# Block 0's attention placed in the last steps of the middle stage, with the last two transposes of x3 on TensorE

**Profile.** One profiled execution on the slowest core, in us unless ns is written; L12 is line 12 of the kernel. 1 busy time (PEld: TensorE's weight loads), 2 busy tenths in 40 slices (PEclk: granted clock), 3 DMA queues, 4 the chain that ended last, 5 costly groups with the idle time before them and its releaser, 6 DMA issues.

```text
span 2574.2 us, 57014 instructions; the slowest of 8 cores (2543.5 to 2574.2 us)
## 1 busy us (share of the span) xinstructions
PE 2061.2 (80%) x21714; PEld 1231.7 (48%) x21828; DVE 1585.8 (62%) x2029; ACT 1241.0 (48%) x1725; POOL 456.6 (18%) x455
## 2 busy tenths in 40 slices
PE   4998767877877777674888888944899999999997
PEld 3443345655655555543555555622344444444443
DVE  4898967777777677543666666522555545545552
ACT  5889756667666666422444443401333333333331
POOL 0012013113122123103444444410000000000000
PEclk8999978788878778776899999976999999999998
DMA  8786445455454455768778777763122121121111
GB/s 211 180 203 172 83 141 142 129 148 147 149 146 129 131 144 141 157 187 230 213 230 235 244 227 220 219 168 134 33 62 62 42 68 56 42 72 52 34 41 41
DMA packets 281094, 351.70 MB, mean 137 GB/s; under 512 B 205952, under 2 KB 207360, under 8 KB 273664
## 3 DMA queue, kind: packets, MB, share of 16 engines
q1 hardware_dynamic: 241120, 168.66, 24.3%
q0 software_dynamic: 32800, 129.06, 18.7%
q10 hardware_dynamic: 6912, 50.33, 5.6%
HBM read 264.89 MB, written 86.32 MB: 136 GB/s over the span
## 4 chain that ended last, share of the span: by engine, by line
PE 42%; DVE 28%; issue 13%; ACT 9%; DMA 4%; SPq 3%; DVEq 1%; ACTq 0%; POOL 0%; POOLq 0%
PE banks L2006 9%; PE banks L1993 9%; DVE cv_sb L547 6%; PE banks L916 6%; PE banks L940 4%; PE banks L1548 4%; DVE rb_sb L803 3%; DVE vo_sb L1701 2%; DVE gl_sb L1711 1%; DVE h_sb L2171 1%; SPq L1500 1%; DMA x3f_sb<-x_sb 1%; ACT g_sb L2074 1%; PE banks L1008 1%; ACT e_sb L786 1%
## 5 line engine op out<-in xcount | busy, mean ns | idle before, releaser
L1993 PE MATMUL banks<-tg_sb,xqT_sb 128*128 128x512 fp8e4 x1024 | 244.2, 382 | 27.7 <-ACT g_sb L2074 27.7
L1993 PE MATMUL banks<-tu_sb,xqT_sb 128*128 128x512 fp8e4 x1024 | 241.9, 379 | 0.0
L547 DVE SCALAR_TENSOR_TENSOR cv_sb<-pre_sb,convs_sb,cv_sb 128x2048 f32<-128x2048 f32 x96 | 225.7, 2351 | 17.8 <-ACT cv_sb L461 8.4
L2006 PE MATMUL banks<-td_sb,hT_sb 128*128 128x512 fp8e4 x1024 | 228.2, 382 | 7.2 <-DMA hT_sb<-h_sb 7.2
L2171 DVE SCALAR_TENSOR_TENSOR h_sb<-banks,xs_sb,g_sb 128x512 bf16<-128x512 f32 x128 | 94.6, 749 | 191.6 <-ACT g_sb L2074 134.0
L865 POOL TENSOR_TENSOR es_sb<-e_sb,c_strict_sb 128x2048 f32<-128x2048 f32 x16 | 72.1, 4504 | 597.0 <-ACT rk_sb L790 597.0
L2074 ACT ACTIVATE g_sb<-banks,xs_sb 128x512 bf16<-128x512 f32 x128 | 84.8, 685 | 182.0 <-PE banks L1993 138.5
L1993 PEld LDWEIGHTS banks<-tg_sb,xqT_sb 128*128 128x128 bf16 x1024 | 97.5, 98 | 148.5 <-issue 39.7
L2006 PEld LDWEIGHTS banks<-td_sb,hT_sb 128*128 128x128 bf16 x1024 | 100.0, 98 | 126.8 <-issue 10.8
L940 PE MATMUL banks<-gw_sb,xnb_sb 128*128 128x512 bf16 x449 | 146.9, 483 | 16.4 <-issue 9.1
L1993 PEld LDWEIGHTS banks<-tu_sb,xqT_sb 128*128 128x128 bf16 x1024 | 100.3, 98 | 120.9 <-issue 0.3
(11 more groups left out here) (290 smaller groups left out, 4279.7 us busy)
## 6 DMA issues: line engine op xcount, KB each, us to landing
wf_sb<-wg ACTq DMA_DIRECT2D x16, 1024.0 KB, 5.2
wf_sb<-wu ACTq DMA_DIRECT2D x16, 1024.0 KB, 5.4
wf_sb<-wd ACTq DMA_DIRECT2D x16, 1024.0 KB, 5.7
wr_sb<-wg POOLq DMA_DIRECT2D x32, 512.0 KB, 7.1
wr_sb<-wu POOLq DMA_DIRECT2D x32, 512.0 KB, 6.6
wr_sb<-wd POOLq DMA_DIRECT2D x32, 512.0 KB, 6.4
xt_sb<-xtok SPq DMA_DIRECT2D x16, 512.0 KB, 4.8
xt_sb<-ffw POOLq DMA_DIRECT2D x16, 512.0 KB, 5.8
```

Of the source, the lines that this page charges most:

```text
L547: V.scalar_tensor_tensor(cv, pre[:, i:i + T], convs_t[:, jj * 4 + i:jj * 4 + i + 1], cv, OP.mult, OP.add).then_inc(*ve.done("cv", jj))
L1993: mm = T_.matmul(pb[bank], xqT_t[c % 2][:, k * 128:(k + 1) * 128], t[:, o:o + 512], start=(k == 0), stop=(k == NCH - 1))
L2006: mm = T_.matmul(pb[4 + half], hT_t[:, k * 128:(k + 1) * 128], td_t[:, o:o + 512], start=(k == 0), stop=(k == 31))
```

**Timings so far.**

| what | value |
|---|---|
| median of 3 runs | 2577.4 us (2574.43 to 2579.28) |
| the profiled execution, slowest core (core 2) | span 2574.2 us |
| other cores of that execution | 2543.5 to 2567.5 us |
| TensorE busy | 2061.2 us, 80% of the span |
| VectorE busy | 1585.8 us, 62% |
| ScalarE busy | 1241.0 us, 48% |
| 1680 to 1720 us of the span: TensorE busy, granted clock | 16.71 us of 40, 0.77 |
| 1720 to 1764 us: the same | 9.47 us of 44, 0.62 |
| 1764 to 1785 us: the same | 7.84 us of 21, 0.50 |
| 1828 to 1870 us (feed-forward): the same | 40.83 us of 42, 0.96 |

**Computes.**

```python
x = _layernorm(x + _L0_attn_ref(x, ...))       # gated delta rule, o_proj, out_proj
x = _layernorm(x + _L0_ffn_ref(x, weight))     # Hadamard, 4-bit activations, ternary weight
x = _layernorm(x + _L1_attn_ref(x, ...))       # this x is x3
x = _layernorm(x + _L1_ffn_ref(x, ...))
# in _L1_attn_ref (softmax over |i - j| <= 128):
q = x @ Wq + bq; k = x @ Wk + bk; v = x @ Wv + bv
return _local_attention(q, k, v)
# in _L1_ffn_ref (8-bit activations, ternary weights, 1024 -> 4096 -> 1024):
gate = jax.nn.silu(_bitlinear(x, w_gate))
up = _bitlinear(x, w_up)
return _bitlinear(gate * up, w_down)
```

**Modification.** Five things. The transposes of x3 of blocks 14 and 15 are eight TensorE transposes and one ScalarE copy in place of a DMA. The first keys, values, query and mask are loaded in step 16 of the middle stage, and the gate weights wait until block 0's x3 has landed; a second set is loaded in step 17. The scores, softmax and transposed probabilities of block 0 are done in step 17, its values, residual, norm and quantization in step 18, in PSUM banks 2 and 3. The tiles of the last stage lie over tiles of the middle stage that are free early, with the up weights in two tiles of 2 MB; gate and up weights are loaded in turn, a megabyte each, with no wait for the last ternary product. TensorE, VectorE and ScalarE enter the last stage without the wait for all engines. The diff, cut:

```diff
@@ -1482,11 +1482,12 @@
                 Y.dma_start(out=s_q1[:, c, :, :], in_=ts_t).then_inc(*st_q1[c % 2].done(c))
             if 0 <= d < NT:
                 Y.wait_ge(*ve("x3", d))
-                if d >= 1:
+                if 1 <= d < NT - 2:
                     Y.wait_ge(*pe("T", d - 1))
                     Y.wait_ge(*st_x3f[(d - 1) % 2](d - 1))
-                Y.dma_start_transpose(out=x3f_t.rearrange("p (k t) -> p k t", k=8),
-                                      in_=x3_t).then_inc(*ld_x3f[d % 2].done(d))
+                if d < NT - 2:
+                    Y.dma_start_transpose(out=x3f_t.rearrange("p (k t) -> p k t", k=8),
+                                          in_=x3_t).then_inc(*ld_x3f[d % 2].done(d))
                 Y.dma_start(out=s_x3[:, d, :], in_=x3_t).then_inc(*st_x3[d % 2].done(d))
...
             if 0 <= d < NT:
-                Y.wait_ge(*ld_x3f[d % 2](d))
+                Y.wait_ge(*(ac("x3f", d) if d >= NT - 2 else ld_x3f[d % 2](d)))
                 Y.dma_start(out=s_x3f[:, d, :, :], in_=x3f_t).then_inc(*st_x3f[d % 2].done(d))
                 Y.wait_ge(*ve("vs", d))
                 Y.dma_start(out=s_v1[:, d, :], in_=vs_t).then_inc(*st_v1[d % 2].done(d))
...
+            if s == NT:
+                first_loads(Y)
+            if s == NT + 1:
+                second_loads(Y)
...
+            if b == NT - 1:
+                T_.wait_ge(*ac("y0", NT - 1, 1))
+                score_products(T_, 0)
...
+            if d >= NT - 2:
+                T_.wait_ge(*ve("x3", d))
+                T_.wait_ge(*(ac("x3f", d - 1) if d == NT - 1 else ac("x2f", NT - 1)))
+                transposes(0, x3_t, ("X3", d))
+                if d == NT - 1:
+                    first_values(T_)
+                T_.wait_ge(*ac("x3f", d))
             if 0 <= d < NT:
-                T_.wait_ge(*ld_x3f[d % 2](d))
+                if d < NT - 2:
+                    T_.wait_ge(*ld_x3f[d % 2](d))
...
+            if b == NT - 1:
+                prob_transposes(T_, 0)
             if 0 <= d < NT:
                 T_.wait_ge(*ve("vs", d))
...
+            if d >= NT - 2:
+                S.wait_ge(*pe("X3", d))
+                S.wait_ge(*pe("T", d - 1))
+                S.wait_ge(*st_x3f[(d - 1) % 2](d - 1))
+                S.activation(x3f_t, pbb[0], AF.Copy).then_inc(*ac.done("x3f", d))
...
+            if b == NT - 1:
+                first_exp(S)
...
                 if d:
                     V.wait_ge(*st_x3[(d - 1) % 2](d - 1))
-                    V.wait_ge(*ld_x3f[(d - 1) % 2](d - 1))
+                    V.wait_ge(*(pe("X3", d - 1) if d - 1 >= NT - 2 else ld_x3f[(d - 1) % 2](d - 1)))
                 V.tensor_scalar(x3_t, r3_t, mv3_t[:, 0:1], rs3_t,
                                 OP.subtract, OP.mult).then_inc(*ve.done("x3", d))
+                if d == NT - 1:
+                    probs_out(V, 0)
+                    attn_out(V, 0)
...
+                if d == NT - 1:
+                    first_norm(V)
+            if b == NT - 1:
+                first_softmax(V)
             if 0 <= a < NT:
                 r2 = r2_t[a % 2]
                 V.wait_ge(*ldr[a % 2](a))
...
+    over_opw = Shelf(R0, R0 + 32768)
+    tg_t = over_opw("tg", 8 * 4096, F8)
+    over_outw = Shelf(R0 + 32768, R0 + 49152)
+    over_on_gl = Shelf(R0 + 114688, R0 + 131072)
+    tu_t = (over_outw("tu0", 8 * 2048, F8), over_on_gl("tu1", 8 * 2048, F8))
...
+    def tiles_free(E):
+
+        E.wait_ge(*PE["mb"]("OP", NT - 1, 1))
+        E.wait_ge(*VE["mb"]("o2", NT - 1))
+        E.wait_ge(*AC["mb"]("osq", NT - 1, 1))
+        E.wait_ge(*AC["mb"]("w8", len(W_TERN) - 1))
+        E.wait_ge(*PE["mb"]("OU", NT - 1, 1))
+        for i in range(NW8):
+            E.wait_ge(*stw8[i].end())
+
+    def first_loads(Y):
+
         Y.wait_ge(*PE["mb"]("OP", NT - 1, 1))
         Y.wait_ge(*VE["mb"]("o2", NT - 1))
         Y.wait_ge(*AC["mb"]("osq", NT - 1, 1))
...
         for kc in range(2):
-            load_key(kc)
-        load_query(0)
+            load_key(Y, kc)
+        tiles_free(Y)
+        load_query(Y, 0)
+        Y.dma_start(out=mask_t, in_=d_mask).then_inc(*ld_mask.done())
+
+    def second_loads(Y):
+
+        Y.wait_ge(*VE["mb"]("x2", NT - 1))
+        load_key(Y, 2)
+        load_query(Y, 1)
+
...
-        def weights(w, t, d, n):
-            t3 = t.rearrange("p (k o) -> p k o", k=8)[:, :, n * 1024:(n + 1) * 1024]
+        def weights(w, t, d, n, m):
+            t3 = t.rearrange("p (k o) -> p k o", k=8)[:, :, m * 1024:(m + 1) * 1024]
             d3 = d.rearrange("p (k o) -> p k o", k=8)[:, :, n * 1024:(n + 1) * 1024]
             G.dma_start(out=t3, in_=d3).then_inc(*wat[w][n].done())
 
         for i in range(NW8):
             G.wait_ge(*stw8[i].end())
         G.wait_ge(*PE["mb"]("OP", NT - 1, 1))
-        for n in range(4):
-            weights("g", tg_t, s_tg, n)
-        G.wait_ge(*PE["mb"]("F", NT - 1, 1))
-        for n in range(4):
-            weights("u", tu_t, s_tu, n)
+        G.wait_ge(*VE["mb"]("o2", NT - 1))
+        G.wait_ge(*ld_x3c[0](0))
+        weights("g", tg_t, s_tg, 0, 0)
+        G.wait_ge(*PE["mb"]("OU", NT - 1, 1))
+        weights("u", tu_t[0], s_tu, 0, 0)
+        for n in range(1, 4):
+            weights("g", tg_t, s_tg, n, n)
+            weights("u", tu_t[n // 2], s_tu, n, n % 2)
         G.wait_ge(*PE["mb"]("T", NT - 1))
         G.dma_start(out=td_t, in_=s_td).then_inc(*wat["d"][0].done())
         for c in range(NT):
...
+    def score_bank(a):
+
+        return 6 if a else 2
+
+    def probs_bank(a):
+
+        return 7 if a else 3
+
+    def values_bank(a, half):
+
+        return (4 if a else 2) + half
+
+    def score_products(T_, a):
+        pe = PE["at"]
+        kcs, ms = near(a)
+        bank = pb[score_bank(a)]
+        T_.wait_ge(*ld_q[a % 2](a))
+        for kc in kcs:
+            T_.wait_ge(*ld_k[kc % 4](kc))
+        for ik, kc in enumerate(kcs):
+            for k in range(NCH):
+                mm = T_.matmul(bank[:, ik * 128:(ik + 1) * 128],
+                               qb_t[a % 2][:, k * 128:(k + 1) * 128],
+                               kr_t[kc % 4][:, k * 128:(k + 1) * 128],
+                               start=(k == 0), stop=(k == NCH - 1))
+        for k in range(NCH):
+            mm = T_.matmul(bank[:, 384:386], kr_t[a % 4][:, k * 128:(k + 1) * 128],
+                           c_t[:, 2 * k:2 * k + 2], start=(k == 0), stop=(k == NCH - 1))
+        mm.then_inc(*pe.done("SC", a))
+
+    def prob_transposes(T_, a):
+        pe, ac = PE["at"], AC["at"]
+        kcs, ms = near(a)
+        T_.wait_ge(*ac("ex", a))
+        for ik in range(len(kcs)):
+            mm = T_.transpose(pbb[probs_bank(a)][:, ik * 128:(ik + 1) * 128],
+                              p_t[:, ik * 128:(ik + 1) * 128], idb)
+        mm.then_inc(*pe.done("PT", a))
+
+    def value_products(T_, a, half):
+        pe = PE["at"]
+        kcs, ms = near(a)
+        for ik, kc in enumerate(kcs):
+            mm = T_.matmul(pb[values_bank(a, half)], pT_t[:, ik * 128:(ik + 1) * 128],
+                           vr_t[kc % 4][:, half * 512:(half + 1) * 512],
+                           start=(ik == 0), stop=(ik == len(kcs) - 1))
+        mm.then_inc(*pe.done("AV", a, half))
+
+    def first_values(T_):
+
+        T_.wait_ge(*VE["at"]("pT", 0))
+        for kc in near(0)[0]:
+            T_.wait_ge(*ld_v[kc % 4](kc))
+        for half in range(2):
+            value_products(T_, 0, half)
+
     def at_tensor(T_):
...
-        stage_over(T_, "mb")
...
+            if a == 1:
+                T_.wait_ge(*VE["mb"]("u3", NT - 1))
+            T_.wait_ge(*ac("xqT", a - 1))
+            score_products(T_, a)
...
+                        wt = t[:, k * 4096 + n * 512:k * 4096 + n * 512 + 512]
+                    else:
+                        o = k * 2048 + n % 4 * 512
+                        wt = t[n // 4][:, o:o + 512]
+                    mm = T_.matmul(pb[bank], xqT_t[c % 2][:, k * 128:(k + 1) * 128], wt,
                                    start=(k == 0), stop=(k == NCH - 1))
                 mm.then_inc(*pe.done("GU", w, c, n))
...
+
+        T_.wait_ge(*ve("r4", 0))
+        quantized_transposes(T_, 0)
+        for s in range(NT + 1):
             a, d = s + 1, s - 1
             if a < NT:
...
+    def first_exp(S):
+
+        tiles_free(S)
+        exp_scores(S, 0)
+
     def at_act(S):
         pe, ve, ac = PE["at"], VE["at"], AC["at"]
-        stage_over(S, "mb")
...
+    def probs_out(V, a):
+        pe, ve, ac = PE["at"], VE["at"], AC["at"]
+        W = 128 * len(near(a)[0])
+        V.wait_ge(*pe("PT", a))
+        if a:
+            V.wait_ge(*pe("AV", a - 1, 1))
+        V.tensor_copy(pT_t[:, 0:W], pbb[probs_bank(a)][:, 0:W]).then_inc(*ve.done("pT", a))
+        V.wait_ge(*ac("ex", a))
+        V.reciprocal(sm_t[:, 2:3], sm_t[:, 1:2]).then_inc(*ve.done("rsum", a))
+
+    def attn_out(V, a):
+        pe, ve = PE["at"], VE["at"]
+        x4 = x4_t[a % 3]
+        V.wait_ge(*ld_x3c[a % 2](a))
```

(201 more changed lines are left out.)

141 lines of the change are left out of this document (14 added, 127 removed).

**Outcome.** The kernel now needs 2.6% less time.

The changed kernel took 2514.9 us (median; 2512.64 to 2516.58), against 2578.3 us for the kernel before in the same comparison: ratio 0.974, 95% interval 0.969 to 0.979. The time forecast was 2521 us, between 2509 and 2535. The profiled execution has a span of 2512.9 us on its slowest core, now core 5. Most readings are therefore of one stretch of the trace: from the start of block 14's ternary product to the first gate product.

A forecast was written before the change was run, and what follows sets the result against it. The prediction took one chain of dependent steps, not any engine's work, as the bound: 24 (transposes) + 34 (gap) - 5 (costs) = 53 us, about 55 with the clock, giving 2521 us, between 2509 and 2535.

The forecast's parts named there:

- The bound: Drain and into the last stage: one chain of dependent steps, no engine's work, sets the time; TensorE mostly waits.
- The transposes: Blocks 14 and 15: DMA transposes of x3, 13.75 and 15.52 us, become TensorE transposes and copies; 24 us go.
- The gap behind the query product: Block 15's query product to first gate product: 42.7 us become about 8, so 34 us go.
- block 0's scores ahead of block 15's Hadamard product: In TensorE's order, these scores wait for their loads; a cost of 3 us.
- The 2 us charged for the softmax and the values: Block 0's softmax and values sit between steps of the chain; a cost of 2 us.
- priced it at 2 us: TensorE idles less and keeps its clock: some more gain, taking the sum from 53 to about 55 us.
- The weights did not bind: Eight 1 MB pieces take some 33 us from about 1681; first gate product near 1725 needs only the first of each.
- The feared 10 to 15 us of late loads: Early loads or stores land as late as the query's 16.36 us; TensorE waits in order, losing 10 to 15 us.
- The way to the slower side: Last stage: lower TensorE clock, or new tile layout adding 4 us to each of 16 steps; 2585 us; slower 0.03.
- 5 of costs: Charged against the gain: 3 us for block 0's scores waiting for loads, 2 us for its softmax and values.

**Why the forecast of a faster kernel was right, and which terms were off.**

**The main cause.** The kernel is faster because a chain of waits at the border of two stages, and not any engine's work, was cut: from the start of block 14's ternary product to the first gate product the median core took 105.5 us before and 50.9 us after, 54.7 us less, out of the 62.5 to 63.4 us by which the whole kernel moved. The runs split it into three parts. With the transposes of x3 (the layer's normalized input) of the last two blocks alone moved from a DMA to TensorE the stretch took 86.3 us (19.2 us less). With the early loads on top, but block 0's attention still behind the drain, the last two steps of the middle stage, it took 67.6 us (18.7 us less again). With the attention in the drain's gaps too it took 50.9 us (the last 16.8 us). The middle part also holds the new order of the weights, the new places of the tiles and the dropped wait for all engines, which no run took apart. The trace of the kernel before puts most of it on the load: on its slowest core 5.2 us passed from the end of block 15's query product to the issue of the query's load, and 16.36 us in the load itself. The early loads alone, with neither of the other two parts, brought 22.2 us, so the parts add only roughly.

**The bound was read rightly.** The prediction said that dependent steps set this stretch while TensorE mostly waits. TensorE's busy time hardly moved (2061.2 us before, 2071.2 us after), and the whole gain is idle time.

**The transposes were oversized for most cores.** The prediction took 29.3 us of DMA transposes from the chain, 5 us for their replacement, 24 us net. Alone they brought 19.2 us on the median core, and put back into the changed kernel they cost 19.2 us. The failing step was to take both durations from one core, the slowest: its pair took 29.3 us, and over the eight cores the pair took 23.4 to 29.3 us, median 25.3. With the transposes alone moved, the query product ended 22.1 us earlier on the median core, and 2.5 us of that came back in the loads behind it. Against the slowest core before (70.5 us into the stretch, 43.8 to 44.3 us with the transposes moved) it is some 26.5 us, 2.0 us of them in faster value products, so for that core the 24 us were right.

**The gap behind the query product was sized rightly.** 42.7 us were to become about 8; on the profiled cores it was 8.4 us, a gain of 34.4 us where 34 were forecast. On the median core it went from 39.7 to 8.4 us. With the attention put back behind the query product the gap was 20.3 us where no store stood in its way, so some 19 us of the old gap were loads and stores and their waits, and 12 us the attention's steps. The 16.8 us that the early attention brought in all are these 12 us, some 3 us of waits for a store that stood ahead of the late attention on VectorE (its gap was up to 25.4 us, median 23.5), and 1.5 us in the drain.

**One cost was right for the slowest cores only, and one was none.** For block 0's scores ahead of block 15's Hadamard product 3 us were charged. TensorE takes its products in the order of the program, and on four cores it did stand before the query's load: 0.8, 3.2, 4.1 and 4.2 us; the other four lost next to nothing. With the scores moved behind block 14's x3 transposes, the ternary products were 20.2 us apart on every core, and the stretch took at most 51.0 us where it had taken up to 54.9. The Trainium skill (PSUM — Partial Sum Buffer, "Engine vs sequencer instructions") says that matmuls start and complete in program order; by that rule the wait falls on whatever stands behind the blocked product, and the run with the scores moved agrees. The 2 us charged for the softmax and the values were wrong in sign. With the attention inside, the query product ended 42.1 to 42.4 us into the stretch on the four cores that waited under 0.7 us for the query; without it, at 43.8 to 44.4 us. The value product of block 15 took 4.3 us at a granted clock of 0.84 on the changed kernel's slowest core, and 5.6 us at 0.64 in the kernel with the transposes alone. The clock over the drain was 0.93 in place of 0.76, so filling the gaps gave time back to the products between them. The prediction had named this and priced it at 2 us; on the slowest cores the two value products went from 5.47 and 5.73 us to 3.61 and 4.31, 3.3 us, of which 2.0 us came with the transposes alone.

**The weights did not bind**, as forecast: no gate product waited for them. Their time was undersized all the same: the pieces of 1 MB landed in a median of 20.9 and 25.0 us in place of 16.0 and 13.8, and all eight took 41 us from the first issue (1682.9 to 1724.1 us), where 33 were forecast, and were there 1.5 us before the first gate product. The feared 10 to 15 us of late loads did not come, and holding the weights back was not the reason: without that hold the weights were issued half a microsecond behind the query, the query still landed within 5.3 us and the stretch took 53.5 us. A query issued behind the weights was not tried.

**The way to the slower side did not open.** From the first gate product to the end it took 788.2 us before and 787.2 us after, so neither the new places of the tiles nor a lower clock cost the last stage anything.

**Why 2521 and not 2515.** On the two slowest cores the stretch shrank by 58.5 us, not 55, and the rest of the span by 2.8 us. The first is 24.2 us up to the query product's end, against 19 (24 less 5 of costs) in the prediction, and 34.4 behind it, against 34: the clock that came back and the softmax that cost nothing. The 0.8 us ahead of the stretch, which the change does not touch, is within what cores differ by; what else moved the whole kernel's median was not isolated. That 2521 came so near is in part luck: the terms were read on the slowest core, where the transposes were longest and the wait for the query was near its 3 us, and on the median core both were smaller.

**What to carry to other kernels.**

At the border of two stages, read what each first step of the new stage waits for, and start those loads, and then the first block's computation, as soon as their own tiles are free; loads and computation were worth about the same here (18.7 and 16.8 us), and the second needs the first, as block 0's scores need their query. A DMA transpose on a chain of waits is priced by the bulk loads that were issued ahead of it and have not landed (2.72 us without them, up to 25.52 among them), so read it on several cores. Work that is put early into an engine's order belongs behind a product whose successor waits anyway: the same scores cost up to 4.2 us in one place and nothing two products later.

**What the hardware showed that was not expected.**

- Two DMA transposes of the same shape, 128 x 1024 bf16, on the same core of the same execution took 25.52 us (issued among eight loads of 1 MB) and 2.72 us (when the loads were through). The Trainium skill (DMA: Bandwidth & Descriptors, "Queues, rings and completion order") says that each DMA engine goes round the queues that have work, a packet at a time; by that rule the transpose shares the engines with the weights and need not stand behind them. Its 25.52 us are no less than the 24.0 us (median) of an up weights' piece on the same core, which has four times its bytes, so its share was small; why, no run here shows.
- Eight TensorE transposes took 0.61 us and the copy out of PSUM 1.02 us, so the copy is the larger part of the replacement. The Trainium skill (TensorE: Matmul & The Clock Gate, "Part 4: PE-mode transpose") says that the output of such a transpose goes to PSUM and that a copy by VectorE is needed after it; the trace agrees on PSUM and the copy, which ScalarE did here.
- Small stores suffer as well. With the attention put back, block 14's query store of 256 KB took 17.06, 20.19 and 18.93 us on three cores, VectorE waited for its tile, and the gap behind the query product there was 22.7 to 25.4 us in place of 20.3.
- The cores of one execution reach the same point of the program up to 36 us apart, and a gain of 4 us on the slower cores of the stretch did not show in the time of the whole kernel.
